# Two layers of a conditioned transformer: attention stacks built on the chip in fp32r instead of through DRAM in bf16

### What is the reference?

```python
# x: (8, 512, 288), c: (8, 288); 16 heads of 18, hidden size 1152; two such layers in a row
sh1, sc1, g1, sh2, sc2, g2 = split(silu(c) @ W_ada + b_ada, 6)
h = layernorm(x) * (1 + sc1) + sh1             # layer 1 also has a weight and a bias in its norms
q, k, v = h @ W_qkv + b_qkv                    # layer 1: no bias
a = softmax((q * 18 ** -0.5) @ k.T) @ v        # per head, over all 512 tokens
x = x + g1 * (a @ W_proj + b_proj)
h = layernorm(x) * (1 + sc2) + sh2
x = x + g2 * (gelu(h @ W_fc1 + b_fc1) @ W_fc2 + b_fc2)
```

### What was edited?

q and k are evacuated once as a high and a low fp32r part, and selection products with a 0/1 matrix (`sel`) put these into stacks of three slots of 18 rows, two heads (at partitions 0 and 64) to a stack. ScalarE and VectorE copy the stacks from PSUM. Only the first unit of the second half is made before `s1` starts; `v`, the other units and their stacks of that half go between the first 13 steps of `s1`. The maxima are cut in two and transposed for each pair of heads (4 steps), and reach the stack by two small DMAs straight from SBUF. The filler products are gone. The lead is 13 steps instead of 18. The modulation vectors are made as rows (288 columns for a product) and transposed. All 8 PSUM banks are in one table: 3 for `s1`, 2 for `s2`, one for `pv`, 2 for the rest in the loop, and 7 for all else outside of it. The buffers `hf` and `xn` of the two norms become one each. The core of the diff:

```diff
-QK_ORDER = (0, 2, 1, 3, 4)
...
+HP = HEADS // 2
+SIDE = 64
+SLOTS = 3
+Q_PARTS = (0, 0, 1)
+K_PARTS = (0, 1, 0)
+KS = SLOTS * HD
+KM = KS + 2
+
+QK_UNITS = (((0, 0, 6), (0, 6, 6)), ((0, 12, 4), (1, 12, 4)), ((1, 0, 6), (1, 6, 6)))
+QK_RING = 2
+
+STACKS = ((2, ((0, 0), (0, 1))), (2, ((0, 2), (1, 0))), (2, ((1, 1), (1, 2))), (1, ((0, 0), (0, 1))),
+          (1, ((1, 0), (1, 1))), (0, ((0, 0), (0, 1))), (0, ((0, 2), (1, 0))), (0, ((1, 1), (1, 2))))
...
-AHEAD = 2 * PER_GROUP + 2
+AHEAD = 13
...
-WARM_STACK, WARM_MAXIMA = 16, 1
...
+def sel_steps(layer, h, unit):
+    return [("sel", layer, h, e) for e, (u, _) in enumerate(STACKS) if u == unit]
...
 def qk_steps(layer, h):
-    steps, n = [], QK_TILES
-    for i in range(n + 1):
-        if i < n:
-            steps.append(("qk", layer, h, i))
-        if i >= 1:
-            steps.append(("qk_out", layer, h, i - 1))
-            steps.append(("qk_rest", layer, h, i - 1))
-        if h == 1 and i in (3, n):
-            steps.append(("stack", layer, int(i == n)))
-    return steps
+
+    if h == 1:
+        return [("qk", layer, h, 2), ("qk_out", layer, h, 2)] + sel_steps(layer, h, 2)
+    return ([("qk", layer, h, 2), ("qk", layer, h, 1), ("qk_out", layer, h, 2)] + sel_steps(layer, h, 2)
+            + [("qk_out", layer, h, 1), ("qk", layer, h, 0)] + sel_steps(layer, h, 1) + [("qk_out", layer, h, 0)]
+            + sel_steps(layer, h, 0))
...
+def first_half_rest(layer):
+
+    at = [(-AHEAD, ("v", layer, HT)), (-AHEAD + 1, ("v_out", layer, HT)), (-AHEAD + 1, ("v", layer, HT + 1)),
+          (-AHEAD + 2, ("v_out", layer, HT + 1))]
+    t = -AHEAD + 3
+    for u in (1, 0):
+        at += [(t, ("qk", layer, 1, u)), (t + 1, ("qk_out", layer, 1, u))]
+        t += 3
+        for step in sel_steps(layer, 1, u):
+            at.append((t, step))
+            t += 2
+    return at
...
-            if t < 0:
-                at[t].append(("warm", layer, WARM_MAXIMA))
-            if s % PER_GROUP == PER_GROUP - 1:
-                g = s // PER_GROUP
-                for stage in range(4):
-                    at[t + stage].append(("mx_cut", layer, g, stage))
-                at[t + 4].append(("mx", layer, g))
-                at[t + 4].append(("mx_out", layer, g))
+            if s % PER_PAIR == PER_PAIR - 1:
+                m = s // PER_PAIR
+                at[t + 1].append(("mx_hi", layer, m))
+                at[t + 2].append(("mx_lo", layer, m))
+                at[t + 3].append(("mx", layer, m))
+                at[t + 4].append(("mx_out", layer, m))
...
+NBANK = 8
+S1_BANKS, S2_BANKS, PV_BANK, LIN_BANKS = (0, 1, 2), (3, 4), 5, (6, 7)
+WIDE_BANKS = (6, 7, 0, 1, 2, 3, 4)
...
-        q_stack = sb("q_stack", (P, HEADS, TOK), BF16)
-        k_stack = sb("k_stack", (P, HEADS, TOK), BF16)
-        qk_part = sb("qk_part", (P, QK_RING, PARTS, HALF), BF16)
-        qk_left = sb("qk_left", (P, QK_RING, HALF))
+        q_stack = sb("q_stack", (P, HP, TOK), F32R)
+        k_stack = sb("k_stack", (P, HP, TOK), F32R)
+        qk_hi = sb("qk_hi", (P, QK_RING, 2, HALF), F32R)
+        qk_lo = sb("qk_lo", (P, QK_RING, 2, HALF), F32R)
+        sel = sb("sel", (P, 2, 2, 3, P), F32R)
...
-        def load_stack(eng, layer, batch, stack, first, slots):
-
-            eng.wait_ge(ones_set, 1)
-
-            wait(eng, s2_done, NS * layer)
-            written = QK_TILES * (2 * layer + 1) + (2 if batch == 0 else QK_TILES)
-            for r in range(QK_RING):
-                wait(eng, qk_out[r], 16 * on_ring(written, QK_RING, r))
-            heads = slice(0, GROUP) if batch == 0 else slice(GROUP, HEADS)
-            for r, part in enumerate(slots):
-                src = qk_dram[part, first:first + C, :].rearrange("(h d) n -> d h n", d=HD)
-                eng.dma_start(stack[HD * r:HD * (r + 1), heads, :], src[:, heads, :]).then_inc(stack_in[batch], 16)
...
-                    sp.wait_ge(qkl_done, q + 1)
-                    rows, r0 = QK_ROWS[m], BLK * HD * m
-                    sp.dma_start(qk_dram[:, r0:r0 + rows, HALF * h:HALF * (h + 1)].rearrange("a r n -> r a n"),
-                                 qk_part[0:rows, q % QK_RING, :, :]).then_inc(qk_out[q % QK_RING], 16)
-                elif kind == "stack":
-                    load_stack(sp, *args, q_stack, 0, Q_SLOTS)
-                    load_stack(sp, *args, k_stack, C, K_SLOTS)
                 elif kind == "mx_out":
-                    layer, g = args
-                    G = 2 * GROUPS * layer + g
-                    h, gg = divmod(g, GROUPS)
-                    taken_out(sp, "mx", layer, g)
-                    wait(sp, mx_in[G % 2], 16 * (G // 2))
-                    sp.dma_start(mx_dram[G % 2, :, :], mx_rows[:, G % 2, :]).then_inc(mx_out[G % 2], 16)
-                    sp.wait_ge(mx_out[G % 2], 16 * (G // 2 + 1))
-                    sp.dma_start(q_stack[KS:KM, GROUP * gg:GROUP * (gg + 1), HALF * h:HALF * (h + 1)],
-                                 mx_dram[G % 2, :, :].rearrange("(a j q) n -> a j (q n)", a=PARTS, j=GROUP)).then_inc(mx_in[G % 2], 16)
+                    layer, m = args
+                    r, h, p = pair_no(layer, m) % MX_RING, m // HP, m % HP
+                    taken_out(sp, "mx", layer, m)
+                    for i in range(2):
+                        sp.dma_start(q_stack[SIDE * i + KS:SIDE * i + KM, p, HALF * h:HALF * (h + 1)].bitcast(F32),
+                                     mx_rows[2 * i:2 * i + 2, r, :].bitcast(F32)).then_inc(mx_in[r], 16)
...
+                if kind == "ada_row":
+                    layer, pair = args
+                    if layer == 0 and pair == 0:
+                        pe.wait_ge(cond_step, 5)
+                    pe.wait_ge(ada_in[2 if layer else pair], 48 * (pair + 2 if layer else 1))
+                    buf = ada_buf(layer, pair)
+                    ps, done = bank_to_fill(pe, *step)
+                    for k in range(3):
+                        rows = P if k < 2 else TAIL + 1
+                        for j, ch in enumerate(ADA_ROWS[pair]):
+                            b0 = C * (ch % 2)
+                            last = mm(ps[32 * j:32 * (j + 1), 0:C], csil_bc[0:rows, k, 0:32], buf[0:rows, k, b0:b0 + C],
+                                      start=(k == 0), stop=(k == 2))
+                    last.then_inc(done, 1)
...
-                            p0, c0, cols = (0, P * f, P) if f < 2 else (TAIL * (f - 2), 2 * P, TAIL)
-                            last = mm(ps[p0:p0 + cols, min(f, 2):min(f, 2) + 1], buf[0:rows, k, b0 + c0:b0 + c0 + cols],
-                                      csil[0:rows, 3, k:k + 1], start=(k == 0), stop=(k == 2))
...
-                elif kind == "warm":
-                    layer, count = args
-
-                    wait(pe, o_evac, 2 * GROUPS * layer)
-                    for _ in range(count):
-                        mm(pv_ps[:, :], w_qkv[:, 0, 0:P], w_qkv[:, 0, 0:TOK], start=True, stop=True)
...
+                elif kind == "ada_t":
+                    layer, pair = args
+                    n = 32 * len(ADA_ROWS[pair])
+                    taken_out(pe, "ada_row", layer, pair)
+                    ps, done = bank_to_fill(pe, *step)
+                    for f in range(2):
+                        tr(ps[:, 64 * f:64 * f + n], ada_rows[0:n, P * f:P * (f + 1)], ident[0:n, 0:n])
+                    tr(ps[0:3 * TAIL, 128:128 + n], ada_rows[0:n, 2 * P:CREP], ident[0:n, 0:n]).then_inc(done, 1)
...
+                elif kind == "sel":
+                    layer, h, e = args
+                    u, both = STACKS[e]
+                    r = qk_use(layer, h, u) % QK_RING
+                    pe.wait_ge(sel_set, 1)
+                    taken_out(pe, "qk", layer, h, u)
+                    ps, done = bank_to_fill(pe, *step)
+                    for b, (tile, lp) in enumerate(both):
+                        which, _ = pair_heads(u, tile, lp)
+                        half = ps[:, HALF * b:HALF * (b + 1)]
+                        mm(half, sel[:, which, 0, lp, :], qk_hi[:, r, tile, :], start=True, stop=False)
+                        last = mm(half, sel[:, which, 1, lp, :], qk_lo[:, r, tile, :], start=False, stop=True)
+                    last.then_inc(done, 1)
...
-                    mm(s1_ps[s % 2][:, :], q_stack[0:KS, head, q0:q0 + P], k_stack[0:KS, head, :],
-                       start=True, stop=True).then_inc(s1_done, 1)
+                    rows, q0 = slice(SIDE * i, SIDE * i + KS), HALF * h + P * qt
+                    mm(ps[:, :], q_stack[rows, p, q0:q0 + P], k_stack[rows, p, :], start=True, stop=True).then_inc(done, 1)
...
-                    fn(qk_part[0:rows, q % QK_RING, 0, :], ps[0:rows, 0:HALF], ACT.Copy).then_inc(qkh_done, 1)
+                    fn(qk_hi[0:rows, n % QK_RING, :, :].rearrange("p b n -> p (b n)"), ps[0:rows, :], ACT.Copy).then_inc(qkh_done, 1)
...
+                elif kind == "sel" and args[2] % 2 == 0:
+                    layer, h, e = args
+                    u, both = STACKS[e]
```

(128 more changed lines are left out.)

458 lines of the change are left out of this document (232 added, 226 removed).

### What did one profiled run look like?

How to read it: one execution, slowest core, us unless ns; L and a number is a source line. 1 busy time by engine, 2 the same in 40 slices (tenths; PEclk the granted TensorE clock), 3 DMA queues, 4 the chain that set the end, 5 groups by cost and what they waited for, 6 DMA issues and landing times. The chain is left out here.

```text
span 409.9 us, 5830 instructions; the slowest of 8 cores (399.3 to 409.9 us)
## 1 busy us (share of the span) xinstructions
PE 318.2 (78%) x2068; PEld 222.7 (54%) x2068; DVE 207.8 (51%) x448; ACT 137.2 (33%) x277; POOL 105.0 (26%) x81
## 2 busy tenths in 40 slices
PE   0875899989779998697789839602879896994797
PEld 0864786858324435375688839201334343583797
DVE  7462205223876777611758443511887877203632
ACT  1124400000345564455223144000346664465120
POOL 6412308030680023200226124700570001000300
PEclk9999856555677888678699897875799999599899
DMA  6905656952000031120000422466200000000000
GB/s 150 255 3 139 209 133 139 185 170 58 18 1 3 2 89 34 40 61 2 0 2 1 122 67 82 133 134 143 74 3 2 4 4 1 3 2 0 14 16 30
DMA packets 26828, 25.91 MB, mean 63 GB/s; under 512 B 4512, under 2 KB 24004, under 8 KB 26800
## 3 DMA queue, kind: packets, MB, share of 16 engines
q1 hardware_dynamic: 26800, 25.54, 25.1%
HBM read 21.30 MB, written 4.23 MB: 62 GB/s over the span
## 5 line engine op out<-in xcount | busy, mean ns | idle before, releaser
L931 DVE TENSOR_REDUCE mx<-s_ps 128x1 f32<-128x512 f32 x128 | 86.3, 687 | 54.6 <-PE s_ps L594 54.1
L755 ACT ACTIVATE probs<-s_ps 128x512 f32<-128x512 f32 x128 | 74.5, 597 | 56.0 <-PE s_ps L614 54.7
L594 PE MATMUL s_ps<-k_stack,q_stack 108*128 108x512 bf16 x128 | 59.0, 461 | 23.3 <-DMA k_stack<-qk_dram 21.5
L614 PE MATMUL s_ps<-q_stack,k_stack 111*128 111x256 bf16 x256 | 55.6, 310 | 1.6 <-ACT probs L755 1.1
L630 PE MATMUL pv_ps<-probs,v_sb 128*32 128x256 f32 x512 | 40.4, 440 | 1.4 <-ACT probs L755 1.4
L614 PEld LDWEIGHTS s_ps<-q_stack,k_stack 111*128 111x128 bf16 x256 | 21.5, 106 | 31.8 <-issue 20.7
L566 PE MATMUL pv_ps<-w_qkv 128*128 128x512 f32 x68 | 37.6, 660 | 0.0
L594 PEld LDWEIGHTS s_ps<-k_stack,q_stack 108*128 108x128 bf16 x128 | 14.1, 110 | 42.6 <-DMA k_stack<-qk_dram 22.5
L674 PE MATMUL lin_ps<-w_fc,hid 128*128 128x288 f32 x216 | 33.9, 319 | 0.0
L558 PE MATMUL lin_ps<-csil,probs 128*32 128x1 f32 (+1 forms) x180 | 24.2, 248 | 11.9 <-DMA probs<-L_cond_b_ada 11.9
L509 PE MATMUL lin_ps<-hpre,w_qkv 128*126 128x256 f32 (+1 forms) x120 | 23.2, 347 | 13.0 <-DVE hpre L913 12.8
(11 more groups left out here) (124 smaller groups left out, 422.7 us busy)
## 6 DMA issues: line engine op xcount, KB each, us to landing
qk_dram<-qk_part SPq DMA_DIRECT2D x16, 189.0 KB
q_stack<-qk_dram SPq DMA_DIRECT2D x12, 216.0 KB
k_stack<-qk_dram SPq DMA_DIRECT2D x12, 216.0 KB
w_stage<-L_cond_W_fc SPq DMA_DIRECT2D x4, 576.0 KB
w_stage<-L_cond_fc_w SPq DMA_DIRECT2D x4, 576.0 KB
probs<-L_cond_W_ada SPq DMA_DIRECT2D x2, 576.0 KB
probs<-L_cond_ada_w SPq DMA_DIRECT2D x2, 576.0 KB
w_stage<-L_cond_W_qkv SPq DMA_DIRECT2D x2, 432.0 KB
```

What stands on the lines that cost most here:

```text
L594: mm(s1_ps[s % 2][:, :], q_stack[0:KS, head, q0:q0 + P], k_stack[0:KS, head, :], start=True, stop=True).then_inc(s1_done, 1)
L614: last = mm(s2_ps[t % 2][:, HALF * i:HALF * (i + 1)], k_stack[0:KM, GROUP * g + j, P * kt:P * (kt + 1)], q_stack[0:KM, GROUP * g + j, HALF ...
L755: fn(probs[:, n % 2, t % GROUP, :], s2_ps[t % 2][:, :], ACT.Exp, scale=SCALE).then_inc(exp_done, 1)
L931: v.tensor_reduce(mx[:, G % 2, i:i + 1], s1_ps[s % 2][:, :], AX.X, ALU.max, negate=True).then_inc(mx_done, 1)
```

### What were the times without the change?

| | us |
|---|---|
| median of 3 runs | 409.35 |
| the profiled execution: span of the slowest core (4) | 409.9 |
| spans of the 8 cores | 399.3 to 409.9 |
| TensorE, matmuls busy | 318.2 (78%) |
| VectorE busy | 207.8 (51%) |
| ScalarE busy | 137.2 (33%) |
| GpSimd busy | 105.0 (26%) |
| granted TensorE clock, mean, core 4 | 0.804 |
| moved by DMA | 25.91 MB |

### Did it help?

The edit cost 1.4% of the run time.

The change made the kernel slightly slower: 417.11 us median (415.27 to 418.77, 4 runs) against 410.0 us (408.44 to 411.98, 4 runs), a ratio of 1.0137 with a 95% interval of 1.0091 to 1.0183. In some executions the cores of one die ran longer at a lower granted clock: the ratios leave these out, the medians hold them (so kernels are compared by their ratios), and the profiled ones of three experiments (late_maxima, banks_and_late, lead_alone) were such, where the loops of the less disturbed die are within 1 us of the medians over the cores given here.

A forecast was written before the change was run, and what follows sets the result against it. The prediction took two stages before the attention loops to hold what the change acts on: 409 less 25 and 19 saved there, plus 11 given back in the loops, less 8 for clock and banks, gives 368 us, range 347 to 388.

The forecast's parts named there:

- What is saved ahead of the loops: Stages before the two attention loops: 25 us saved before layer 0's loop, 19 us between 250 us and layer 1's loop.
- fp32r stacks and transposes for each pair: In the loops: two transposes of the maxima for each of 16 pairs a layer, charged 6 us after what they replace.
- The added work as a whole: Given back in the loops: 5 us for modulation of layer 1 and 6 us for transposes, 11 us in the sum.
- The clock and the freed banks: A clock less held down in layer 0 and the freed banks may return 8 us.
- The other side named: Shorter lead and small DMAs of maxima make each of 128 loop steps 0.4 us longer, 51 us: 419 us; slower 0.04.

The follow-up runs named there:

- late_maxima: The changed kernel with the maxima's low part one step later, their transposes two steps later and s1 15 steps ahead instead of 13: 415.31 us median, no ratio.
- banks_and_late: The changed kernel with three banks for the rest, two for s1, the maxima later and s1 15 steps ahead: 402.08 us median, 0.9726 of the kernel before.
- lead_alone: The changed kernel with three banks for the rest, two for s1 and s1 15 steps ahead, maxima left in place: 406.01 us, 0.9786 of the kernel before.

### Why was the prediction wrong?

The forecast was 368 us (347 to 388), with 0.93 on faster by over 1%; the kernel took 417.1, 1.4% slower than before. **The main cause is in the two attention loops: they became 26.5 and 14.3 us longer, which gives back the 41.1 us gained before and between them.** The rows of TensorE split this growth (means over the cores, 42.0 us in all, an estimate): 18.9 us are the lower clock, 12.0 are TensorE standing idle, 11.2 are more work.

- *What is saved ahead of the loops: right.* The forecast had 25 us saved before the first loop and 19 between the loops. Measured at the median core: 24.7 and 16.4. Ahead of loop 0 the time went mostly with the clock: what the lower level adds to TensorE's work there fell from 39.4 to 17.6 us and the work from 44.4 to 34.7, while idle time rose by 6.4. Between the loops it was the wait for the stacks: TensorE's idle time fell from 37.3 to 22.7 us. TensorE was busy with selection products for 7.5 to 12.8 us ahead of a loop, by core, where 8 to 12 was put.
- *fp32r stacks and transposes for each pair: they cost less than put.* The forecast charged 6 us in the loops for the transposes. Where nothing else is woven in, eight steps take 7.6 us before and 7.7 after, and TensorE's work in the whole of loop 1 grew by 0.9 us, so these changes cost almost nothing by themselves.
- *The added work as a whole was sized about right.* The forecast put 11 us (modulation 5, transposes 6), and 11.2 came. But 10.3 of them are in loop 0, where the products of layer 1's modulation and their transposes, all ahead of the loop before, keep TensorE busy for 9 to 12 us by core, at the clock as it was, instead of the 5 put. That the sum fits is luck.
- *The clock and the freed banks: the step that failed.* The sum took 8 us off the loops for a better clock and for banks that the change frees. Instead the lower clock and TensorE's idle time added 18.9 and 12.0 us. The waits that the new order of steps makes were not priced: TensorE's order puts the transposes of the maxima one step behind a cut that VectorE makes only after its evacuations, twice as often as before. The freed banks did not help either: in the loop the rest (projection, norm, fc1, modulation) had two banks instead of three, which I had seen and not priced.
- *The other side named* (0.4 us more on each of 128 steps, 51 us, 419 us in all) came within 2 us of the time, at a chance of 0.04, and partly by luck: 51 us in the loops were put and 40.8 came. Its shape was wrong: the layer-1 loop loses nothing in its first 32 steps and 15.1 us in the last 31, where projection, norm and fc1 are woven in. The small DMAs of the maxima do not appear among TensorE's waits.

What makes the woven part slow was found by runs. In the loop the first score pass (s1) runs some steps ahead of the second. With three banks for the rest and s1 15 steps ahead instead of 13, the changed kernel took 406.0 us in the median, 0.9786 of the kernel before (0.9673 to 0.99); with the maxima's transposes also two steps later 402.1 us, 0.9726 (0.9545 to 0.9908). The third bank alone took 414.6 us, 1.0044 (0.9883 to 1.0204), and its interval tells it neither from the kernel before nor from the changed one. So the missing two steps of lead, or the place that they give the transposes among the woven steps, together with the missing bank, turned a gain of 2 to 3% into a loss of 1.4%; no kernel had the longer lead with two banks and the transposes where they were. With both put right TensorE's idle time in the loops is 22.5 us, below the 25.0 of the kernel before (37.0 with the change); work and low clock stay above it.

Most of the rest of the loss passes through the clock. In the last 31 steps of layer 1, +15.2 us in the mean, 4.9 are idle time, 2.2 work (four s1 products more stand there, for the shorter lead) and 8.0 the lower clock. After a wait of 2.4 us 16 value products took 1.93 us instead of 1.07, and the time at 1.2 GHz in the loops rose from 16.1 and 8.5 us to 41.0 and 26.6. All 24 stretches at the lower level in those steps begin within 2 us of the end of a wait of 1.3 us or more; each core has five such waits there now and had one before. Filler products ahead of those waits brought the low clock down to 34.6 and 17.1 us and left the loops as long as they were (107.5 and 88.7 us), in a kernel of 420.4 us: they added 14.4 us of work and saved 14.2 of idle time and clock.

The Trainium skill ("TensorE: Matmul & The Clock Gate", section "A second HAM failure mode: psum-queue depth-cycling") tells of a bf16 kernel in which short idles of TensorE between groups of products, as PSUM banks are cycled, made its clock swing between half and full. The traces agree as far as they go: such waits stand ahead of the falls. But the kernel with the bank, the lead and the later transposes waited less (22.3 us idle in the loops) and still had 39.3 and 22.6 us at the lower level, and in loop 0 the clock of one core fell with no wait above 0.34 us in the 10 us ahead. So waits alone do not set it here, and what does besides stays open.

Open as well: loop 0 lost 12 us more than loop 1. Work explains most of it by the split (10.3 us more in loop 0, 0.9 in loop 1). With two thirds of layer 1's modulation products left out that work fell by 4.7 us, but the loop by only 2.5, in a kernel of 412.5 us; the copies and vector work of the modulation, and the weight splits beside them, were not taken apart.

### What carries over to other kernels?

When work is moved off a serial stage into a software pipeline, price the waits of the new order, and the clock that may fall with them, and not only the busy time: check for each in-order engine how many steps lie between a result and its use, and how many buffers the woven work has left. Keep such constants (lead, banks for each use) as parameters and tune them again after a rewrite; here two steps of lead and one bank were worth 3.5% (from 1.0137 to 0.9786 of the kernel before). Compare loops in blocks of equal steps, the plain ones and the woven ones apart: it shows at once whether the inner work or the weaving has become dearer.

### What did the runs show of the hardware?

- A product of the first score pass, 512 columns in fp32r from 54 rows, is no dearer in the loop than the bf16 one from 108 rows: eight plain steps take 7.7 us against 7.6, with TensorE busy for 6.3 and 6.8 of them. Its weight load is nearly twice as long (183 ns median against 97 to 104 by core) and does not show in the steps.
- TensorE's clock fell at its waits in loops at 2.4 GHz. In the last 31 steps of layer 1 all 24 stretches at 1.2 GHz with the change, and all 8 before, begin within 2 us of the end of a wait of 1.3 to 2.9 us. How long they last differs: 3.4 to 10.2 us after a wait of 2.9 us before the change; 17.1 us on five of eight cores after waits of 2.3 and 1.0 us in the kernel with the bank, the lead and the later transposes. A fall without such a wait is also seen (104.4 to 121.5 us, core 0 with the change, TensorE busy for 7.5 of the 8 us ahead).
- The cores of one execution, with equal work on different data, spread over 12.6 to 20.5 us with the change and 5.9 to 14.5 before (4 and 17 executions that enter the ratios); the slowest sets the metric.
